# Attention B: other blocks for GpSimd's squares, joined roots and arctangents, and an earlier square on ScalarE

### What does this kernel compute?

```python
q = _l2norm(to_heads(q))
k = _l2norm(to_heads(k))
cos = jnp.einsum('bhsd,bhtd->bhst', q, k)
g_dist = jnp.arccos(jnp.clip(cos, -1.0 + EPS, 1.0 - EPS)) * SPHERE_RADIUS
attn_score = (1.0 + g_dist / BANDWIDTH ** 0.5) ** (-D_INTRINSIC - ALPHA)
n_r = jnp.sum(attn_score, axis=-1)
n_c = jnp.sum(attn_score, axis=-2)
k_tilde = (n_r ** (-A))[..., :, None] * attn_score * (n_c ** (-A))[..., None, :]
probs = k_tilde / jnp.maximum(jnp.sum(k_tilde, axis=-1, keepdims=True), 1e-12)
out = jnp.einsum('bhst,bhtd->bhsd', probs, v)
```

### What does the change do?

GpSimd's first 8 blocks, each behind the signs of one pair, have 23 x 128 = 2944 columns instead of 3072. Behind them come blocks of 1024, 4096 and 2048 columns instead of 4096 and 2048. From head 1 on ScalarE takes the roots of pairs 0 and 1, and 2 and 3, in one instruction each, and it squares tile 15 ahead of root 6 instead of between roots 6 and 7. In every head the arctangents are taken for two pairs at a time.

```diff
-            beside_clips, pair_cols = 3 * T // 2, 2 * T
+            beside_clips, by_pool = 23 * P, (NT - 1) * T
             early = [(k * beside_clips, (k + 1) * beside_clips) for k in range(PAIRS)]
-            by_pool = (NT - 1) * T
-            squares = early + [(c, min(c + pair_cols, by_pool)) for c in range(PAIRS * beside_clips, by_pool, pair_cols)]
-            squares_of = [next(k + 1 for k, (_, c1) in enumerate(squares) if c1 >= min((p + 1) * pair_cols, by_pool)) for p in range(PAIRS)]
+            squares = early + [(PAIRS * beside_clips, 12 * T), (12 * T, 14 * T), (14 * T, by_pool)]
+            squares_of = [next(k + 1 for k, (_, c1) in enumerate(squares) if c1 >= min((p + 1) * 2 * T, by_pool)) for p in range(PAIRS)]
+            root_groups = [(0, 1), (2, 3), (4,), (5,), (6,), (7,)]
...
+                        def root_pairs(head, pairs):
+                            tiles = flat(2 * pairs[0], 2 * pairs[-1] + 1)
+                            if head == 0:
+                                act.wait_ge(neg_ready, 2 * pairs[-1] + 2)
+                                nc.scalar.activation(tiles, tiles, ACT.Square).then_inc(self_squared, 1)
+                                act.wait_ge(self_squared, pairs[-1] + 1)
+                            elif pairs[-1] == PAIRS - 1:
+                                act.wait_ge(self_squared, PAIRS + head)
                             if head > 0:
-                                act.wait_ge(squared, (head - 1) * len(squares) + squares_of[p])
-                            nc.scalar.activation(pair, pair, ACT.Abs_reciprocal_sqrt, bias=1.0, scale=-1.0).then_inc(rooted, 1)
+                                act.wait_ge(squared, (head - 1) * len(squares) + squares_of[pairs[-1]])
+                            nc.scalar.activation(tiles, tiles, ACT.Abs_reciprocal_sqrt, bias=1.0, scale=-1.0).then_inc(rooted, len(pairs))
+
+                        def square_last(head):
+                            act.wait_ge(neg_ready, head * NT + NT)
+                            nc.scalar.activation(f[:, NT - 1, :], f[:, NT - 1, :], ACT.Square).then_inc(self_squared, 1)
+
+                        def arctangents(head, pairs):
+                            act.wait_ge(c_taken, number(head, "numerators", (pairs[-1] + 1) * per_pair))
+                            tiles = flat(2 * pairs[0], 2 * pairs[-1] + 1)
+                            nc.scalar.activation(tiles, tiles, ACT.Arctan).then_inc(arctaned, len(pairs))
...
                         for h in range(H):
-                            for p in range(PAIRS):
-                                root_pair(h, p)
-                            for p in range(PAIRS):
-                                act.wait_ge(c_taken, number(h, "numerators", (p + 1) * per_pair))
-                                nc.scalar.activation(flat(2 * p, 2 * p + 1), flat(2 * p, 2 * p + 1), ACT.Arctan).then_inc(arctaned, 1)
+                            for pairs in [(p,) for p in range(PAIRS)] if h == 0 else root_groups:
+                                if h > 0 and pairs == (PAIRS - 2,):
+                                    square_last(h)
+                                root_pairs(h, pairs)
+                            for p in range(0, PAIRS, 2):
+                                arctangents(h, (p, p + 1))
```

More of the change, by code:

```diff
@@ L1897, in _ @@
                     def _(act):
[L1898 to L1906, removed]
-                            if head > 0:
-                                act.wait_ge(squared, (head - 1) * len(squares) + squares_of[p])
-                            nc.scalar.activation(pair, pair, ACT.Abs_reciprocal_sqrt, bias=1.0, scale=-1.0).then_inc(rooted, 1)
+                        def root_pairs(head, pairs):
[6 more added lines that the diff above has]
+                                act.wait_ge(self_squared, PAIRS + head)
+                            if head > 0:
+                                act.wait_ge(squared, (head - 1) * len(squares) + squares_of[pairs[-1]])
[7 more added lines that the diff above has]
+                            nc.scalar.activation(tiles, tiles, ACT.Arctan).then_inc(arctaned, len(pairs))
                         def log_run(head, run):
```

### What did one profiled run look like?

How to read it: one execution, slowest core, us unless ns; L and a number is a source line. 1 busy time by engine, 2 the same in 40 slices (tenths; PEclk the granted TensorE clock), 3 DMA queues, 4 the chain that set the end, 5 groups by cost and what they waited for, 6 DMA issues and landing times. The chain is left out here.

```text
span 2941.2 us, 29503 instructions; the slowest of 8 cores (2895.1 to 2941.2 us)
## 1 busy us (share of the span) xinstructions
PE 2212.1 (75%) x10276; PEld 776.8 (26%) x10276; DVE 2569.6 (87%) x3526; ACT 2371.8 (81%) x2074; POOL 940.2 (32%) x560
## 2 busy tenths in 40 slices
PE   6899998799957878667786686766667676676846
PEld 3222222445412222222222122222222222222213
DVE  5888887456679999999999999999999999999943
ACT  1576776411268999999999999999999999999991
POOL 1122223100110715336253352624427254261500
PEclk8798999788757878778778778888888888788887
DMA  2000000100110000000000000000000000000001
GB/s 85 21 17 16 15 15 10 46 1 22 43 43 11 1 11 1 11 11 0 11 1 11 11 1 11 1 11 11 1 11 1 11 5 7 11 1 0 1 1 42
DMA packets 28592, 39.68 MB, mean 13 GB/s; under 512 B 5965, under 2 KB 23501, under 8 KB 28445
## 3 DMA queue, kind: packets, MB, share of 16 engines
q1 hardware_dynamic: 28301, 37.69, 4.7%
q10 hardware_dynamic: 144, 0.10, 0.0%
HBM read 27.62 MB, written 9.96 MB: 13 GB/s over the span
## 5 line engine op out<-in xcount | busy, mean ns | idle before, releaser
L1894 POOL TENSOR_TENSOR ab_f<-ab_f 128x3072 f32<-128x3072 f32 (+2 forms) x150 | 794.7, 5307 | 1147.4 <-DVE ab_neg L1813 1147.4
L1807 DVE TENSOR_SCALAR ab_f<-ab_psC 128x1024 f32<-128x1024 f32 (+1 forms) x614 | 598.6, 1033 | 36.3 <-PE ab_psC L1725 20.6
L1823 DVE TENSOR_TENSOR ab_f<-ab_psC,ab_f 128x1024 f32<-128x1024 f32 (+1 forms) x615 | 590.7, 1033 | 4.7 <-PE ab_psC L1729 3.0
L1754 PE MATMUL ab_psX<-ab_f,ab_per_right 128*128 128x512 f32 x640 | 371.3, 664 | 292.0 <-ACT ab_f L1924 291.8
L1725 PE MATMUL ab_psC<-ab_qs,ab_ks 97*128 97x512 bf16 (+1 forms) x1024 | 413.3, 443 | 145.1 <-DVE ab_f L1807 101.9
L1725 PE MATMUL ab_psC<-X 97*128 97x512 bf16 (+1 forms) x1024 | 404.6, 434 | 121.1 <-DVE ab_f L1807 93.5
L1933 ACT ACTIVATE ab_f<-ab_f 128x2048 f32<-128x2048 f32 x256 | 491.1, 1919 | 1.0
L1910 ACT ACTIVATE ab_f<-ab_f 128x4096 f32<-128x4096 f32 x128 | 454.8, 3608 | 22.6 <-POOL ab_f L1894 21.7
L1942 ACT ACTIVATE ab_f<-ab_f 128x4096 f32<-128x4096 f32 x128 | 450.8, 3603 | 1.0 <-DVE ab_f L1823 0.8
L1729 PE MATMUL ab_psC<-ab_neg,ab_two 128*128 128x512 fp8e4 x1024 | 424.7, 415 | 0.0
L646 ACT ACTIVATE aa_pt<-aa_ps 128x512 f32<-128x512 f32 (+3 forms) x640 | 301.7, 541 | 126.4 <-PE aa_ps L673 123.9
(11 more groups left out here) (222 smaller groups left out, 2074.8 us busy)
## 6 DMA issues: line engine op xcount, KB each, us to landing
f_ew<-in_expert_w SPq DMA_DIRECT2D x4, 1024.0 KB
parts_b_q<-pb_part SPq DMA_DIRECT2D x24, 128.0 KB
parts_b_k<-pb_part SPq DMA_DIRECT2D x24, 128.0 KB
aa_q<-parts_a_q SPq DMA_DIRECT2D x31, 96.0 KB
aa_k<-parts_a_k SPq DMA_DIRECT2D x31, 96.0 KB
X<-in_x SPq DMA_DIRECT2D x4, 512.0 KB, 6.8
parts_a_q<-pa_part SPq DMA_DIRECT2D x24, 64.0 KB, 1.9
parts_a_k<-pa_part SPq DMA_DIRECT2D x24, 64.0 KB, 1.9
```

Source lines behind the costliest of these rows:

```text
L1754: nc.tensor.matmul(psX[k % 2][:], per_right[:], f[:, i, c:c + BANK], start=True, stop=False)
L1807: last = nc.vector.tensor_scalar(place_of(n)[:, a:b, :], cosine, CLIP, -CLIP, ALU.min, ALU.max)
L1823: last = nc.vector.tensor_tensor(place_of(n)[:, a:b, :], numerator, place_of(n)[:, a:b, :], ALU.mult)
L1894: nc.gpsimd.tensor_tensor(cols, cols, cols, ALU.mult).then_inc(squared, 1)
```

### How long did it take before?

| what | value |
|---|---|
| time, median of 3 runs | 2907.7 us |
| span in the profiled execution, slowest core (core 7) | 2941.2 us |
| spans of the cores in it | 2895.1 to 2941.2 us |
| granted TensorE clock, median of cores 0 to 3, and 4 to 7 | 0.859, 0.823 |
| busy: TensorE, VectorE, ScalarE, GpSimd | 75%, 87%, 81%, 32% |
| signs on VectorE (4096 columns), mean | 2606 ns |
| square on GpSimd of 2048, 3072, 4096 columns | 3599, 5307, 7015 ns |
| ScalarE's waits for GpSimd's squares | 21.7 us in all, 15 waits |
| root on ScalarE (4096 columns), mean | 3608 ns |
| arctangent on ScalarE (4096 columns), mean | 3603 ns |

### What happened to the run time?

The kernel now needs 1.0% less time.

The changed kernel took 2884.5 us, against 2913.3 us for the kernel before (medians of 10 runs each, the 3 of before among them). The ratio is 0.9898, with a 95% interval of 0.9868 to 0.9928. That is 21 to 38 us won, most likely 30 (2913.3 x 0.0102). The range of 2868 to 2889 us held it. Of the 8.5 us between the forecast of 2876 us and 2884.5 us, 5.6 us lie in the kernel before, whose median is 2913.3 us in 10 runs and was 2907.7 us in 3. Ratios in this document are worked out without those executions in which one half of the chip ran at a lower clock.

The account below looks back on a forecast made before the run. GpSimd's block plus VectorE's signs was taken to set the clip-phase period. Root 7 1.75 us earlier and joined arctangents 0.3 us gave 2.1 us per head; over 15 heads, 2907.7 - 31.5 = 2876 us, range 2868 to 2889.

Parts of the forecast that it names:

- the queue behind the last signs: GpSimd's squares after a head's last signs: about 17.5 us instead of 15.84, root 6 waiting about 1.6 us more.
- GpSimd sets the round: Clip phase: period is GpSimd block plus signs, 5.31 + 2.23 us; 2944 columns take 5.09 us, period falls 0.22 us.
- the square would vanish into the wait ahead of root 6: ScalarE's roots: the 1.89 us square runs during the wait for root 6, so root 7 starts 1.75 us earlier.
- the joined roots win nothing: ScalarE's roots before root 6: joining them wins only waiting.
- the joined arctangents: ScalarE's arctangents: joining eight to four saves part of a start-up four times, 0.2 to 0.4 us a head, say 0.3.
- about 1 us of reserve at the loop's other end: Start of next round: VectorE, freed 1.5 us earlier with about 1 us idle, and ScalarE both turn up early enough.
- The strongest way to a slower kernel: Clip phase stays at 7.54 us, longer queue holds roots 6 and 7, late wake-ups cost 0.8 us: 2917 us; slower 0.02.
- The sum of 31.5 us: Whole kernel: the total gain over 15 heads at 2.1 us per head, taken from 2907.7 us.

### Why was the prediction right?

The main cause of the 30 us is a trade between GpSimd and ScalarE in the loop that the 15 heads run through, which needs both of its halves. Shorter blocks make each of the seven rounds of the clip phase 0.22 us shorter (7.54 to 7.32 us), 1.5 us per head, and push the columns saved there into the queue behind the last signs, where they cost 1.64 us. The early square pays for that queue: it puts ScalarE's 1.9 us square into the wait ahead of root 6, so that root 7 follows root 6 at once. The runs bear this out. The period of a head is the time from one head's last signs to the next head's. With the blocks alone the period of a head rose by 0.14 us, with the early square alone it fell by 0.5 to 1.1 us on the mean of a core, and with both it fell by 1.7 us. Joining the arctangents adds the last 0.37 us. The changed kernel's period is 122.74 us instead of 124.80 us, 2.06 us less, and 15 times that is 31 us, against 30 us by the ratio of the times (interval 21 to 38).

Point by point:

- The prediction held that GpSimd sets the round, since VectorE's signs can end only 2.15 us behind GpSimd's block. It held: the block fell from 5.31 to 5.09 us, the round from 7.54 to 7.32 us, and the 2.15 us stayed. The 5.09 us were right, but not by the working that was given for them: 1.72 ns a column makes 5.06 us for 2944 columns, while 5.31 us scaled from 3072 columns makes 5.09 us. Blocks of 2688 columns (4.67 us) showed the limit: there the signs never met a block, took 2.29 us, and the round stopped at 7.15 us, VectorE's own, for which the prediction had 7.09 us (4.8 + 2.29). The median signs went from 2661 to 2450 to 2285 ns over blocks of 3072, 2944 and 2688 columns. The Trainium skill gives a reason, in "SBUF — State Buffer", section "🔬 SBUF: two separate sides": some VectorE instructions and GpSimd need one pair of ports, which is "an exclusive lock, not a bandwidth split", so that the later one stands still until the other is done. The trace agrees with that. In the kernel before, signs that the block overlapped by 0.38 us took 2.53 us and signs that it overlapped by 0.68 us took 2.83 us, and both ended 2.15 us behind the block. So they lose the whole overlap but for some 0.14 us, and are not slowed in proportion.
- It held that the queue behind the last signs would take about 17.5 us instead of 15.84, and root 6 would wait about 1.6 us longer. Measured: 17.48 us and 1.64 us.
- It held that the square would vanish into the wait ahead of root 6, and root 7 would start 1.75 us earlier than before, all counted from the start of the head. It did: measured from the last signs root 7 ends 0.19 us earlier, which with the 1.5 us of the rounds makes 1.7 us.
- It held that the joined roots win nothing. With the joins alone the roots were 0.2 us shorter, and the wait at root 6 was 0.2 us longer.
- It put the joined arctangents at 0.3 us per head. This term was too small: 28.16 us became 27.79 us, 0.37 us per head. It missed by 1 us in all.
- It gave VectorE about 1 us of reserve at the loop's other end, so that ScalarE's earlier finish would come through whole. It did, on all 8 cores alike: at that end VectorE still waited 0.3 to 1.15 us for ScalarE in every head, and the periods of a core agree to 0.03 us. How near the limit was, the early square alone showed. There VectorE's wait for the powers vanished in most heads, the first clips of the next head waited 0.85 to 3.1 us for TensorE, and the periods ran from 123.1 to 126.1 us. On the mean of a core only 0.5 to 1.1 us came through. The shorter rounds bring VectorE to that place 1.5 us earlier, which is the second reason why the two halves need each other.
- The strongest way to a slower kernel, a round that GpSimd does not set, at 7.54 us and 2917 us in all, did not happen: the round followed the block to 7.32 us. The sum of 31.5 us is 2 us above what the ratio gives, well inside its interval.

### What carries over to other kernels?

In a loop over several engines, a piece of work taken out of one phase turns up in the next, so count both before cutting a block: here 1.5 us saved in the rounds came back as 1.6 us of queue, and only an engine that stood idle in front of that queue made it a gain. Read the round of a phase as a sum of two rows on different engines (5.31 + 2.23) and find the size at which the other engine's own round takes over (7.15 us here), because beyond it smaller blocks only lengthen the queue. Joining instructions pays only on the engine and in the stretch that the loop waits for: 0.37 us for the arctangents, nothing for the roots in front of a wait.

### What did the runs show of the hardware?

The stage's length was the same on all cores to 0.1 us in the changed kernel (granted clock 0.856 to 0.862) and to 0.4 us in the kernel before, although its granted clock went from 0.821 to 0.860 over the cores. With the early square alone it went from 1796.7 to 1805.6 us. The mean clock does not put these in order: from 990 to 2700 us it was 0.82 on core 0, whose stretch was the shortest, and 0.83 on cores 2 and 3, whose stretches were the longest (1805.6 and 1805.4 us).

What differs between a short and a long head is the clock in the few microseconds in which a head ends and the next one's first clips start. Here are two heads of core 3 with the early square alone, one with a period of 123.1 us and one with 126.1 us: VectorE's first clips, and TensorE's two matmuls of the same form beside them.

```profile
1216.66 4.68 DVE L1808 TENSOR_SCALAR ab_f<-ab_psC 128x512 f32<-128x512 f32 x5 [0.85 <-PE ab_sums L1767]
...
1216.54 1.12 PE L1755 MATMUL ab_psX<-ab_f,ab_per_right 128*128 128x512 f32 x2
```

```profile
1465.19 2.36 DVE L1808 TENSOR_SCALAR ab_f<-ab_psC 128x1024 f32<-128x1024 f32 x2 [1.28 <-PE ab_sums L1767]
1468.45 1.29 DVE L1808 TENSOR_SCALAR ab_f<-ab_psC 128x512 f32<-128x512 f32 x2 [0.91 <-PE ab_psC L1726]
1470.66 1.23 DVE L1808 TENSOR_SCALAR ab_f<-ab_psC 128x1024 f32<-128x1024 f32 x1 [0.92 <-PE ab_psC L1726]
...
1465.06 2.08 PE L1755 MATMUL ab_psX<-ab_f,ab_per_right 128*128 128x512 f32 x2
```

The view by stretch of the two places gives the length, the busy time of TensorE, its weight loads, VectorE, ScalarE and GpSimd, and then the granted clock (1.00 and 0.50):

```profile
1216.00:1222.00 6.00, 5.33 (x31) 2.17 (x32) 5.30 (x9) 6.00 (x9) 0.00 (x0) 1.00 0.00 0
1464.00:1469.00 5.00, 4.95 (x22) 2.28 (x23) 2.90 (x3) 3.74 (x5) 0.00 (x0) 0.50 0.00 0
```

At the lower of its two levels (1.2 GHz) the pair of matmuls took 2.08 us instead of 1.12 us, and VectorE's waits for TensorE were 3.1 us instead of 0.85 us. That the clock makes the periods of all the long heads is read from these two, and why it was still at the lower level there in one head and not in another is not shown. The kernels in which VectorE has time in reserve at this place do not show such a spread.

The square of 3072 columns on GpSimd took 5307 ns, of 4096 columns 7015 ns, and of 1024 columns 1892 ns: 1.67 ns per column and 0.18 us per instruction (7015 - 5307 = 1708 for 1024 columns; 5307 - 3 x 1708 = 183). An extra block in the queue is therefore cheap; its columns are not.
